# Mask addition on VectorE, probability copies on ScalarE, and three small products split by rows and columns, in a gated cross-attention layer

### What does this kernel compute?

```python
x = layer_norm(x, g_norm);  q = x @ Wq                 # x was normalised once before
k, v = split(context @ Wkv)                            # 16 heads of 64
k = concat([null_k, k]);  v = concat([null_v, v])      # one null position in front
sim = where(mask, (q * s) @ (k * s).T, -max)           # s*s = 1/8
out = softmax(sim) @ v @ Wout
x = x + tanh(g_xattn) * layer_norm(out, g_out)
t = layernorm(x);  e = argmax(softmax(t @ Wr));  p = max(softmax(t @ Wr))
x = x + tanh(g_ffn) * p * (gelu(t @ W1[e] + b1[e]) @ W2[e] + b2[e])
```

### Which lines change?

The mask bias was added by a matmul into PSUM ahead of each half of the scores; now VectorE adds it as it moves the scores from PSUM into the buffer of the probabilities in SBUF, and takes the maxima there. The exponentials read and write that buffer. ScalarE copies the transposed probabilities in place of VectorE, between the two halves of the exponentials, and the null exponentials come after these copies. The null scores and the router logits swap their operands: the small matrix becomes the weights, four sequences write four quarters of 32 columns, and a copy by ScalarE and a transpose follow. The null products of the output are laid out so that pairs of them use the two halves of the rows.

```diff
 def null_scores(g, bank):
-    for b in range(GT):
-        rows = slice(b * P, (b + 1) * P)
-        for k in range(KD):
-            pe.matmul(bank[:, b * 2 * H:(b + 1) * 2 * H], x_split[:, g % 2, 0, k, rows],
-                      wqn_split[:, k, :, :].rearrange("p s h -> p (s h)"),
-                      start=(k == 0), stop=False, skip_group_check=True)
-            ins = pe.matmul(bank[:, b * 2 * H:b * 2 * H + H], x_split[:, g % 2, 1, k, rows],
-                            wqn_split[:, k, 0, :], start=False, stop=(k == KD - 1), skip_group_check=True)
+    for k in range(KD):
+        for part in range(2):
+            for b in range(GT):
+                ins = pe.matmul(bank[b * ROWS_EACH:(b + 1) * ROWS_EACH, 0:P],
+                                wqn_twice[:, k, :, :].rearrange("p s h -> p (s h)"),
+                                x_split[:, g % 2, part, k, b * P:(b + 1) * P].bitcast(F32),
+                                start=(k == 0 and part == 0), stop=(k == KD - 1 and part == 1),
+                                skip_group_check=True)
     return ins
+def turn_tall(bank, count):
+    pe.wait_ge(tall_ready, count)
+    return pe.transpose(bank[:, P:2 * P], tall[:, :], ident[:, :])

 def score(n):
...
-        pe.wait_ge(exp_done, 2 * n)
-    for h in range(2):
-        p = slice(h * DH, (h + 1) * DH)
-        pe.matmul(ps_s[:, h * GP:(h + 1) * GP], head_one[p, :],
-                  mask_bias[p, g * GT:(g + 1) * GT, :].rearrange("p b n -> p (b n)"),
-                  start=True, stop=False, skip_group_check=True)
+        pe.wait_ge(masked, 2 * n)
...
 def add_null(g):
...
-    for b in range(GT):
-        ins = pe.matmul(ps_acc[:, b * D:(b + 1) * D], null_pT[0:GT * H, :], nw_rows[0:GT * H, b, :],
-                        start=False, stop=True, skip_group_check=True)
+    for at in range(2):
+        for half in range(2):
+            b, p = 2 * half + at, slice(half * DH, (half + 1) * DH)
+            ins = pe.matmul(ps_acc[:, b * D:(b + 1) * D], null_pT[p, :], nw_rows[p, at, :],
+                            start=False, stop=True, skip_group_check=True)

 def router_logits():
-    for b in range(GT):
-        for k in range(KD):
-            ins = pe.matmul(ps_a[:, b * E:(b + 1) * E], h2T[:, k, b * P:(b + 1) * P],
-                            wr_sb[:, k, :], start=(k == 0), stop=(k == KD - 1))
+    for k in range(KD):
+        for b in range(GT):
+            ins = pe.matmul(ps_a[b * ROWS_EACH:(b + 1) * ROWS_EACH, 0:P],
+                            wr_sb[:, k, :, :].rearrange("p s e -> p (s e)"),
+                            h2T[:, k, b * P:(b + 1) * P], start=(k == 0), stop=(k == KD - 1),
+                            skip_group_check=True)

 # ScalarE
 def exponentials(n, half):
     act.wait_ge(nmax_ready, 2 * n + half + 1)
     for b in range(GT):
-        ins = act.activation(probs[n % 2][:, half * GT + b, :],
-                             ps_s[:, half * GP + b * P:half * GP + (b + 1) * P], ACT.Exp,
-                             bias=nmax[:, half, b:b + 1], scale=SCALE, accum_out=sums[:, half, b:b + 1])
-        if half == 0 and b == 1:
-            act.wait_ge(diff_ready, n + 1)
-            act.activation(null_exp[:, :, :], null_diff[:, :, :], ACT.Exp).then_inc(null_exp_done, 1)
+        scores = probs[n % 2][:, half * GT + b, :]
+        ins = act.activation(scores, scores, ACT.Exp, bias=nmax[:, half, b:b + 1], scale=SCALE,
+                             accum_out=sums[:, half, b:b + 1])
     ins.then_inc(exp_done, 1)
+def take_probs(n):
+    for half, bank in enumerate((ps_b, ps_c)):
+        act.wait_ge(probs_turned, 2 * n + half + 1)
+        act.activation(probsT[:, half * GT:(half + 1) * GT, :],
+                       bank[:, :].rearrange("p (j n) -> p j n", j=GT), ACT.Copy).then_inc(pT_ready, 1)
...
     exponentials(n, 0)
+    if n >= 1:
+        take_probs(n - 1)
+    null_exponentials(n)
     if n + 1 < UNITS:
         take_q(n + 1)
     exponentials(n, 1)

 # VectorE, maxima(n), per half; its take_probs is gone
+    scores = probs[n % 2][:, half * GT:(half + 1) * GT, :]
     dve.wait_ge(scored, 2 * n + half + 1)
-    dve.tensor_reduce(rowmax[:, half, :],
-                      ps_s[:, half * 512:(half + 1) * 512].rearrange("p (j n) -> p j n", n=P),
-                      AX_X, ALU.max).then_inc(row_max, 1)
+    dve.tensor_tensor(scores, ps_s[:, half * GP:(half + 1) * GP].rearrange("p (b n) -> p b n", n=P),
+                      mask_bias[:, g * GT:(g + 1) * GT, :], ALU.add).then_inc(masked, 1)
+    dve.wait_ge(masked, 2 * n + half + 1)
+    dve.tensor_reduce(rowmax[:, half, :], scores, AX_X, ALU.max).then_inc(row_max, 1)
```

More of the change, by code:

```diff
@@ L87, in flamingo_layer @@
         nk_row = sb("nk_row", [P, DH])
-        wr_sb = sb("wr_sb", [P, KD, E])
+        wr_sb = sb("wr_sb", [P, KD, P // GT // E, E])
         gates = sb("gates", [P, 2])
@@ L99, in flamingo_layer @@
         wqn = sb("wqn", [P, KD, H])
-        wqn_split = sb("wqn_split", [P, KD, 2, H], F32R)
+        wqn_twice = sb("wqn_twice", [P, KD, 2, H])
+        tall = sb("tall", [P, P])
         nv_diag = sb("nv_diag", [P, HP, P])
@@ L103, in flamingo_layer @@
         warm = sb("warm", [P, 1])
-        nw_rows = sb("nw_rows", [P, GT, D])
+        nw_rows = sb("nw_rows", [P, 2, D])
         nsn = sb("nsn", [P, B, H])
@@ L112, in flamingo_layer @@
         recip = sb("recip", [P, 2, GT])
-        null_p = sb("null_p", [P, 2, GT * H])
+        null_p = sb("null_p", [P, 2, P])
         null_pT = sb("null_pT", [P, P])
@@ L268, in flamingo_layer @@
         mask_ready = sem("mask_ready")
+        masked = sem("masked")
         wqn_ready = sem("wqn_ready")
@@ L274, in flamingo_layer @@
         side_high = sem("side_high")
+        tall_ps = sem("tall_ps")
+        tall_ready = sem("tall_ready")
         side_free = sem("side_free")
@@ L356, in highs_before, with talls_before @@
             return sum(side_of(m) in TURN_CTX + TURN_X for m in range(n))
+        def talls_before(n):
+            return (n > 1) + sum(side_of(m) in (NULL_SCORES, LOGITS) for m in range(n))
         def turns_h2(n):
@@ L385, in v_counts @@
             return len(units) - by_dve, by_dve
-        N_ROWS, N_MASK, N_SMALL = 6, 2, 4
-        HEADS_MADE, FILLING_MADE, CONSTANTS_MADE = 8, 17, 25
+        N_ROWS, N_MASK, N_SMALL = 6, 1, 5
+        NULLS_MADE, FILLING_MADE, CONSTANTS_MADE = 5, 14, 22
+        ROWS_EACH = P // GT
         HALF = INNER // 2
@@ L429, in _ @@
             sp.dma_start(gout_row[:, :], row_of(g_out)).then_inc(small_in, 16)
-            sp.dma_start(wr_sb[:, :, :], w_r.rearrange("(k p) e -> p k e", p=P)).then_inc(small_in, 16)
+            for k in range(KD):
+                sp.dma_start(wr_sb[:, k, :, :], over(w_r[k * P:(k + 1) * P, :], 1, ROWS_EACH // E)).then_inc(small_in, 16)
             for g in range(2, NG):
@@ L550, in _ @@
             power_x(0)
-            make(pool.memset(head_one[:, :], 0.0))
-            for half in range(2):
-                make(pool.memset(head_one[half * DH:half * DH + 1, :], 1.0))
             pool.wait_ge(x_split_ready, 2)
+            make(pool.memset(null_p[:, :, :], 0.0))
             make(pool.memset(nv_diag[:, :, :], 0.0))
             for half in range(2):
-                v = nv_diag[half * DH:(half + 1) * DH].rearrange("p c (b h) -> p c b h", h=H)
+                v = nv_diag[half * DH:(half + 1) * DH].rearrange("p c (b h) -> p c b h", h=ROWS_EACH)
                 make(pool.affine_select(out=v, in_=v, compare_op=ALU.not_equal, fill=1.0, base=-half,
-                                        pattern=[[-2, HP], [0, P // H], [1, H]], channel_multiplier=0))
+                                        pattern=[[-2, HP], [0, GT], [1, ROWS_EACH]], channel_multiplier=0))
             make(pool.memset(rows_of[:, :], 1.0))
             make(pool.affine_select(out=rows_of[:, :], in_=rows_of[:, :], compare_op=ALU.is_ge, fill=0.0,
-                                    base=0, pattern=[[-H, GT]], channel_multiplier=1))
+                                    base=0, pattern=[[-ROWS_EACH, GT]], channel_multiplier=1))
             make(pool.affine_select(out=rows_of[:, :], in_=rows_of[:, :], compare_op=ALU.is_ge, fill=0.0,
-                                    base=H - 1, pattern=[[H, GT]], channel_multiplier=-1))
+                                    base=ROWS_EACH - 1, pattern=[[ROWS_EACH, GT]], channel_multiplier=-1))
             make(pool.memset(filling[:, :], 0.0))
@@ L667, in _ @@
         def _(pe):
-            pe.wait_ge(pool_made, 5)
+            pe.wait_ge(pool_made, 4)
             def turn_x(bank, k):
@@ L760, in score @@
                         ins = pe.matmul(ps_s[:, h * GP + b * P:h * GP + (b + 1) * P], qT[p, cols], kT[p, cols],
-                                        start=False, stop=True, skip_group_check=True)
+                                        start=True, stop=True, skip_group_check=True)
                         if b == GT - 1:
@@ L821, in turn_null @@
```

(84 more changed lines are left out.)

17 lines of the change are left out of this document (3 added, 14 removed).

### What does the profiler show before the change?

The page is one execution under the profiler, slowest core; times in us unless marked ns, Lnnn a source line. Parts: engine busy times, 40 slices in busy tenths (PEclk is TensorE's granted clock), DMA queues, the critical chain, the costliest instruction groups (busy, mean ns, idle before and its releaser), DMA issues.

```text
span 523.4 us, 10436 instructions
## 1 busy us (share of the span) xinstructions
PE 483.3 (92%) x3577; PEld 418.6 (80%) x3577; DVE 312.5 (60%) x907; ACT 227.2 (43%) x850; POOL 143.9 (27%) x155
## 2 busy tenths in 40 slices
PE   6898999999999999999999899659997999999995
PEld 5577778878878878878877688548896999999994
DVE  4599885556887675887675986846544222222221
ACT  3355654464654555564554454332332223332231
POOL 3435631132513125523125222330213101111011
PEclk9798999999999999999999999978989899999998
DMA  8901886685000001000001000179906999999980
GB/s 252 318 20 51 255 256 212 202 280 190 28 1 1 1 2 43 1 1 1 1 2 43 0 1 3 49 250 354 314 11 227 366 356 337 335 337 337 331 259 16
DMA packets 61682, 79.08 MB, mean 151 GB/s; under 512 B 5370, under 2 KB 53949, under 8 KB 61632
## 3 DMA queue, kind: packets, MB, share of 16 engines
q1 hardware_dynamic: 59808, 74.17, 43.2%
q0 software_dynamic: 1728, 4.23, 2.2%
q10 hardware_dynamic: 96, 0.04, 0.0%
HBM read 55.96 MB, written 22.99 MB: 151 GB/s over the span
## 4 chain that ended last, share of the span: by engine, by line
PE 74%; DVE 19%; issue 3%; ACT 1%; POOL 1%; DVEq 0%; POOLq 0%
PE ps_acc L782 8%; PE ps_acc L968 7%; PE ps_s L968 7%; PE ps_c L978 7%; PE ps_b L978 7%; PE ps_a L719 6%; PE ps_b L729 5%; PE ps_c L813 5%; PE ps_s L760 4%; PE ps_d L705 4%; DVE rowmax L1585 3%; PE ps_b L800 2%; PE ps_c L800 2%; PE ps_s L753 2%; DVE probsT L1621 2%
## 5 line engine op out<-in xcount | busy, mean ns | idle before, releaser
L1084 ACT ACTIVATE probs<-ps_s,nmax 128x128 f32<-128x128 f32 x256 | 90.3, 365 | 84.0 <-DVE nmax L1594 84.0
L611 POOL TENSOR_TENSOR probs<-probs,recip 128x512 f32<-128x512 f32 x64 | 69.0, 1079 | 202.9 <-DVE recip L1608 202.9
L782 PE MATMUL ps_acc<-wout_split,oT 128*128 128x256 f32 x384 | 56.7, 300 | 9.1 <-DVE oT L1626 9.0
L782 PEld LDWEIGHTS ps_acc<-wout_split,oT 128*128 128x128 f32 x384 | 50.1, 199 | 13.7 <-DVE oT L1626 10.8
L1585 DVE TENSOR_REDUCE rowmax<-ps_s 128x4 f32<-128x512 f32 x64 | 44.0, 687 | 23.9 <-PE ps_s L760 22.0
L641 POOL DMA_INDIRECT out_dram<-y_sb,xs_sb x20 | 19.9, 996 | 130.4 <-DVE y_sb L1663 130.4
L719 PE MATMUL ps_a<-x_split,wq_split 128*128 128x512 f32 x192 | 53.4, 414 | 1.3 <-DVE x_split L1230 1.3
L1084 ACT ACTIVATION_READ_ACCUMULATOR probs<-ps_s,nmax 128x1 f32 x256 | 52.4, 205 | 0.0
L1168 ACT ACTIVATE hT<-ps_acc,b_cur 128x128 f32<-128x128 f32 x80 | 22.8, 368 | 53.8 <-PE ps_acc L968 49.1
L705 PE MATMUL ps_d<-ctx_split,wk_split 128*128 128x512 f32 x160 | 41.9, 392 | 2.2 <-DVE wk_split L1264 2.2
L813 PEld LDWEIGHTS ps_c<-probsT,v_sb 128*64 128x64 f32 x512 | 27.7, 138 | 19.4 <-DVE probsT L1621 10.4
(11 more groups left out here) (225 smaller groups left out, 810.9 us busy)
## 6 DMA issues: line engine op xcount, KB each, us to landing
w_sb<-in_L_ffn_W_dram SPq DMA_DIRECT2D x40, 1024.0 KB, 8.1
rows_list<-filling SPq DMA_DIRECT2D x8, 2210.0 KB, 8.4
xs_sb<-rows_list SPq DMA_DIRECT2D x21, 130.0 KB, 4.0
b_sb<-in_L_ffn_b_dram SPq DMA_DIRECT2D x20, 128.0 KB, 8.7
x_sb<-in_x_dram SPq DMA_DIRECT2D x4, 512.0 KB, 6.5
ctx_sb<-in_ctx_dram SPq DMA_DIRECT2D x4, 384.0 KB, 4.0
wq_raw<-in_L_xattn_Wq_dram SPq DMA_DIRECT2D x2, 512.0 KB, 6.2
wout_raw<-in_L_xattn_Wout_dram SPq DMA_DIRECT2D x1, 1024.0 KB, 10.0
```

Source lines behind the costliest of these rows:

```text
L611: pool.tensor_tensor(part, part, over(recip[:, half, :], 2, P), ALU.mult).then_inc(probs_ready, 1)
L782: ins = pe.matmul(ps_acc[:, b * D:(b + 1) * D], oT[:, o, b * P:(b + 1) * P], wout_split[:, w, hp, :], start=(hp == 0 and b % 2 == 0 and i ...
L1084: ins = act.activation(probs[n % 2][:, half * GT + b, :], ps_s[:, half * GP + b * P:half * GP + (b + 1) * P], ACT.Exp, bias=nmax[:, half, ...
```

### How fast was the old version?

| what | value |
|---|---|
| median of 3 runs | 525.35 us (521.88 to 525.41) |
| profiled execution | 525.28 us, span 523.4 us |
| TensorE busy, whole span | 483.3 us (92%) |
| VectorE, ScalarE, GpSimd busy | 312.5, 227.2, 143.9 us |
| TensorE busy, 160 to 200 us | 38.81 of 40 us |
| TensorE busy, 290 to 340 us | 43.26 of 50 us |
| TensorE busy, 340 to 520 us | 166.69 of 180 us |
| granted clock, 100 to 340 us and 340 to 520 us | 1.00 and 0.94 |

### Faster or slower?

The kernel now needs 1.0% less time.

The changed kernel takes 517.68 us (516.79 to 519.69, 4 runs) against 524.52 us before (521.88 to 525.41, 4 runs): a ratio of 0.990, 95% interval 0.986 to 0.994. The forecast was 510.5 us, range 503 to 519.

What follows compares the result with a forecast made beforehand. TensorE was taken to bound the attention. About 15 us less work there, plus 4 us from ScalarE's copies, less 4 us of stalls, made net 15 us less and 510.5 us, range 503 to 519.

Steps and rivals of the forecast that it cites:

- TensorE bounds the attention, with hardly a gap: Attention stage: TensorE sets the time, its groups follow with hardly a gap, and VectorE and ScalarE have slack.
- The mask pair: Scores in the attention: mask products put the score products 0.23 us behind their own start, 7.4 us over 32 units.
- The small products give 8 us: TensorE in the attention: null products of the output 4 us less, router logits 3 us, null scores 1 us.
- ScalarE's copies spare TensorE 4 of 7.7 us of waiting: Ahead of the weighted sums: copying probabilities on ScalarE avoids VectorE's queue behind router work, 4 us of 7.7 us idle.
- About 4 us go back in waits for the output's low part: Attention units: ScalarE's added copies end the output's low part later, giving small stalls in some units, 4 us in all.
- The rival, a delay of the low part in nearly every unit: ScalarE's in-order queue delays it about 0.6 us beyond slack, 19 us over 32 units, 530 us; slower by over 1%: 0.07.

### Why the forecast had the direction right and the size wrong

The main cause of the measured gain is the new form of the three small products, and of it the router logits most of all. With the small products alone the kernel took 511.1 us against 523.7, a ratio of 0.976; with the logits alone 516.7 us against 523.6. The moves of the mask and of the probability copies took a part of this away: alone they made the kernel slower, 527.0 us against 523.7. The two parts sum to -12.5 + 3.4 = -9.1 us; the whole change gave -6.8 us. A unit below is the work on one pair of heads for four sequences; the attention has 32, counted from 0.

**TensorE bounds the attention, with hardly a gap.** Right for most units, but read from one of them; the losses below fell on those where TensorE did wait. Where a group of its instructions shrank and nothing else happened, the step from one unit to the next shrank by the same: 11.13 to 10.26 us with the small products alone where null products of the output stand.

**The mask pair (the two mask products ahead of a unit's scores) is worth the 0.23 us between its start and that of the scores, 7.4 us in all.** This step failed in its size. With the pair left out and nothing in its place, the step from one unit to the next shrank by 0.11 to 0.12 us and the kernel from 523.7 to 519.9 us. The pair had covered the load of the first weights of the scores: they were loaded from the pair's start on, and without it the load began with the first score and the scores took 1.09 and not 0.99 us to the next group. The Trainium skill says the same of TensorE ("TensorE: Matmul & The Clock Gate", Step-by-step: what each phase is for): it pulls a weight load ahead of running matmuls where row groups do not conflict or the load goes to the spare weight buffer. The trace of the kernel before agrees, with the load starting 0.22 us ahead of the first score, beside the mask pair.

**The small products give 8 us: 4 from the null products, 3 from the logits, 1 from the null scores.** The work on TensorE came near the forecast: null products 8.0 to 4.9 us in the changed kernel, logits 1.85 to 0.64 us and a transpose of 0.20 us, null scores 0.56 us less in each of two units. In the profile of the small products alone that is some 6 us: 4.5 us up to the last unit, and 0.9 and 1.0 us for the last group's null products and logits. The Trainium skill recommends this swap with column tiling for a small moving operand ("TensorEngine Tiling (Array Packing)", When to Use Tiling), and the 0.64 us bear it out. What the step missed is the clock. In the expert stage the old logits stood alone between expert tiles, took 2.32 us, and the expert product behind them (the same 32 instructions in both kernels) took 6.68 us, in three other kernels with the old logits 5.1 to 5.5 us; behind the new form 3.75 us. The granted clock from 363 to 410 us was 0.91 with the old logits and 1.00 with the new ones alone. So the logits alone were worth 6.9 us and not 3: by the traces 3.4 us of work (2.4 up to the last unit, 1.0 in the last group) and 1.4 to 2.9 us of clock behind them; what is left is not traced to a cause. That these products beat their 8 us was luck in this sense: the term for the clock was not in the sum.

**ScalarE's copies spare TensorE 4 of 7.7 us of waiting.** Right: 4.3 us of waiting were left. With the copies alone, two steps behind router work fell by 1.1 us each, though that kernel took 522.5 us against 523.6, a ratio of 0.996.

**About 4 us go back in waits for the output's low part.** The waits grew by 3.8 us in the changed kernel (9.0 to 12.8), as forecast. They stand in single units, as the forecast has it. The step failed in taking these for all that goes back. Three things came on top. First, the addition ahead of the maxima delays the exponentials by 1.0 us (3.56 us behind the scores in the changed kernel, 2.54 with the copies moved alone), and VectorE's fixed order then puts a router part of 2.43 us ahead of the copy of the keys: the scores waited 4.8 us in the changed kernel, where their group had waited 2.0 us before; with the copies moved but the mask left on TensorE it waited 1.0 us. No wait for keys was in the forecast. In two like units these waits made the step 9.8 us long in place of 9.07. Second, in the last units, where TensorE has nothing to fill its waits with, the granted clock from 330 to 363 us was 0.64 with both moves, alone and in the changed kernel, against 0.84 before, and the stretch from the last scores to the first expert tile took 28.2 and 27.6 us against 25.2. How much of that the moves cause is open, since with both moves and the order of the next point put back it took 25.8 us. Third, the first null scores were put ahead of a value projection that had filled a wait; with that order put back the kernel took 515.4 us against 517.7, and the step there 15.5 us and not 18.4. Steps around it take part of that back: three units later the lead was 1.6 us.

**The sum.** The moves were forecast at 7.4 us of gain (7.4 for the mask, 4 for the copies, less 4) and lost 3.4 us: this is the step that failed most. The small products were forecast at 8 us and gave 12.5 us. Two errors of opposite sign left the forecast 7 us too low; that the measured time still fell into the range is owed to the second, which was not foreseen. Together the two parts gave 2.3 us less than the sum of each alone, and the cause of that is open.

**The rival, a delay of the low part in nearly every unit, with 530 us.** It did not come true for the whole change; in the stretch from 160 to 200 us TensorE was busy all 40 us in the changed kernel. The 530 us add its 19 us to the 4 us of stalls already counted. The moves alone, at 527.0 us, came nearest to it, but by another path: they lost by the keys and in the last units.

Open is the share of each of the three losses; the addition by itself, with the copies left on VectorE, was not run. Open also are two spells at the lower clock that some profiles have and others of like kernels lack: one in the sixth expert tile, before and with the mask left out (5.46 us of hidden products before, 3.83 us in the changed kernel), so it is not put down to the old logits; and one in the changed kernel from 293.0 to 299.9 us, behind waits of 1.5 us for keys and 1.6 us for the low part. There the step took 13.7 us; with the old order of the first null scores the same waits stood there, the clock stayed at 1.00 from 292 to 300 us, and the step took 12.4 us.

### What carries over to other kernels?

Price a matmul by what its neighbours do without it, since a cheap one may cover the weight load of the next: the two mask products here were worth half of their slot. Products with few columns can also cost in what follows them, as the router logits did in the expert stage and not in the attention, so look at the time of the same instructions just behind. Before work is put in front of a reduction that starts a chain over several engines, look for what stands further back in each fixed order; here a delay of 1.0 us became a wait for keys in the units where a router part stood ahead of their copy.

### What was not expected of the hardware?

- TensorE's granted clock fell at 377.2 us, inside the last group's old logits (8 products of 8 columns, 16 instructions, behind an idle time of 0.83 us), and stayed at 0.51 until 384.1 us, with TensorE shown as busy throughout; the expert product there took 6.68 us in place of 3.75 us. Behind the new form, with the same idle time ahead of it, the clock stayed at 1.00. In the attention, between dense products, the old logits left the clock at 1.00 (160 to 200 us). Which property of the old form made it fall is not shown. The Trainium skill describes such a gate ("TensorE: Matmul & The Clock Gate", What's actually happening): low speed is the resting state, and activity lifts it. The rise at 384.1 us, late in the expert product, agrees.
- The exponentials took 393 ns each reading SBUF and 365 ns reading PSUM, and VectorE's reduction 686 ns from SBUF and 687 ns from PSUM: moving the scores to SBUF made neither faster.
